# Expert tiles that are sure to be full, listed early and begun beside the finishing steps of the last batch

**Profile.** The page is one execution under the profiler, slowest core; times in us unless marked ns, Lnnn a source line. Parts: engine busy times, 40 slices in busy tenths (PEclk is TensorE's granted clock), DMA queues, the critical chain, the costliest instruction groups (busy, mean ns, idle before and its releaser), DMA issues.

```text
span 1074.1 us, 32328 instructions
## 1 busy us (share of the span) xinstructions
PE 1009.1 (94%) x10544; PEld 755.5 (70%) x10545; DVE 772.0 (72%) x2100; ACT 769.7 (72%) x1088; POOL 222.2 (21%) x310
## 2 busy tenths in 40 slices
PE   4899999999999999999999999999999999499980
PEld 3677777777777777777777777777777765399980
DVE  4877777777777777777777777788777876344433
ACT  2788888888888888888888888888888886144430
POOL 3301111111111111111111111111111112155554
PEclk8899999999999999999999999999999999699995
DMA  7545555555555555555555555555555554122216
GB/s 216 181 159 173 174 169 171 171 179 179 179 179 179 179 179 179 179 179 179 179 175 172 177 171 174 171 176 175 176 177 177 178 163 147 29 70 63 64 46 183
DMA packets 156606, 172.71 MB, mean 161 GB/s; under 512 B 48618, under 2 KB 100846, under 8 KB 156574
## 3 DMA queue, kind: packets, MB, share of 16 engines
q1 hardware_dynamic: 150526, 165.26, 47.5%
q0 software_dynamic: 4896, 6.63, 2.0%
q10 hardware_dynamic: 1152, 0.41, 0.2%
HBM read 36.83 MB, written 22.08 MB: 55 GB/s over the span
## 4 chain that ended last, share of the span: by engine, by line
PE 91%; DMA 2%; SPq 2%; ACT 1%; issue 1%; DVE 1%; POOL 0%; ACTq 0%; POOLq 0%; DVEq 0%
PE scores L735 31%; PE o_sum L747 27%; PE scratch L672 8%; PE scratch L661 7%; PE scores L855 5%; PE scores L866 5%; PE scratch L657 4%; PE scratch L708 1%; SPq L535 1%; ACT probs L972 1%; PE scratch L713 1%; DMA q_rep<-q_parts 1%; PE scratch L666 1%; PE scratch L729 1%; DMA xT_and_ctx<-expert_outputs 1%
## 5 line engine op out<-in xcount | busy, mean ns | idle before, releaser
L972 ACT ACTIVATE probs<-scores 128x800 f32<-128x800 f32 (+1 forms) x640 | 604.9, 973 | 110.6 <-PE scores L735 104.2
L1118 DVE TENSOR_SCALAR probs<-probs 128x800 f32<-128x800 f32 (+1 forms) x640 | 410.9, 663 | 63.0 <-ACT probs L972 55.8
L735 PE MATMUL scores<-q_stack,k_stack 128*128 128x400 f32 x1536 | 427.9, 385 | 8.6 <-DMA q_stack<-q_rep 5.7
L735 PEld LDWEIGHTS scores<-q_stack,k_stack 128*128 128x128 f32 x1536 | 248.3, 190 | 111.4 <-issue 52.8
L747 PE MATMUL o_sum<-probs,v_both 128*17 128x200 f32 x6144 | 309.6, 334 | 0.0
L747 PEld LDWEIGHTS o_sum<-probs,v_both 128*17 128x17 f32 x6144 | 154.7, 97 | 123.3 <-issue 47.5
L617 POOL DMA_INDIRECT expert_rows<-rows,row_atu x64 | 75.2, 1175 | 464.2 <-DVE row_atu L1215 235.9
L672 PE MATMUL scratch<-w_turned,ctxT 128*128 128x128 f32 x768 | 102.0, 276 | 0.0
L672 PEld LDWEIGHTS scratch<-w_turned,ctxT 128*128 128x128 f32 x768 | 100.3, 192 | 0.2 <-DVE v_both L1055 0.2
L661 PE MATMUL scratch<-ctxT,w_turned 128*128 128x512 f32 x186 | 85.2, 567 | 0.0
L1055 DVE COPY v_both<-scratch 128x512 f32<-128x512 f32 x93 | 63.8, 686 | 10.8 <-PE scratch L672 10.8
(11 more groups left out here) (146 smaller groups left out, 750.5 us busy)
## 6 DMA issues: line engine op xcount, KB each, us to landing
k_stack<-k_hi SPq DMA_DIRECT2D x192, 256.0 KB, 2.7
k_stack<-k_lo SPq DMA_DIRECT2D x192, 256.0 KB, 2.7
expert_rows<-fill SPq DMA_DIRECT2D x32, 406.2 KB
xT_and_ctx<-in_ctx_dram SPq DMA_DIRECT2D x16, 704.0 KB
ctx_nat<-in_ctx_dram SPq DMA_DIRECT2D x16, 704.0 KB
q_rep<-q_parts SPq DMA_DIRECT2D x124, 50.0 KB, 1.9
q_stack<-q_rep SPq DMA_DIRECT2D x124, 50.0 KB
v_both<-expert_rows SPq DMA_DIRECT2D x57, 65.0 KB, 1.8
```

The costliest lines, as they stand in the source:

```text
L735: last = nc.tensor.matmul(score_banks(c)[:, m, :], k_stack[p][:, g, t * P:(t + 1) * P], q_stack[p][:, g, :, :], start=True, stop=True)
L972: nc.scalar.activation(probs_of(c), score_banks(c), ACT.Exp, scale=SCALE).then_inc(exp_ready, 1)
L1118: nc.vector.tensor_scalar(chunk, chunk, LOW, HIGH, ALU.max, ALU.min).then_inc(probs_ready, 1)
```

**Old kernel.**

| what | value |
|---|---|
| time, median of 3 runs | 1077.06 us (1076.58 to 1077.75) |
| time of the profiled execution | 1075.98 us |
| its span in the profile | 1074.1 us |
| PE busy | 1009.1 us (94%) |
| DVE busy | 772.0 us (72%) |
| ACT busy | 769.7 us (72%) |
| PE matmuls of the expert tiles, L855 and L866 | 62.5 and 61.7 us |

**Task.**

```python
# x (32, 100, 128), ctx (32, 1444, 128), 16 heads of 8, 8 experts, top 2, hidden 512, all float32
def attention(Q, K, V, mask):
    q, k, v = heads(Q @ W_q.T), heads(K @ W_k.T), heads(V @ W_v.T)
    scores = clip(einsum('bhqd,bhkd->bhqk', q, k) / sqrt(8), -50, 50)
    e = exp(scores)
    attn = e / sum(e, -1)
    return merge(einsum('bhqk,bhkd->bhqd', attn, v)) @ W_o.T

def ffn(x):
    probs = softmax(einsum('bnd,de->bne', x, gate_w))
    top_p, top_i = top_k(probs, 2)
    comb = sum(one_hot(top_i, 8) * (top_p / sum(top_p))[..., None], axis=2)
    h = gelu_tanh(einsum('bnd,edf->benf', x, w1))
    return einsum('bne,bend->bnd', comb, einsum('benf,efd->bend', h, w2))

x = x + attention(layernorm(x), ctx, ctx, mask)
return x + ffn(layernorm(x))
```

**Change tried.** A first table of 32 tiles is worked out on VectorE in six parts during the chunks of batch 31, from the counts that stand after batch 29. It lists only tiles that the rows of batches 0 to 29 fill wholly. SyncE loads the first eight of them once the rows of those batches are scattered and the values of batch 30 are weighed. In batch 31 the values of tiles 8 to 10 are weighed in chunks 18 and 19. The expert tiles begin behind the last values, and each finishing step of batch 31 follows a certain tile on each engine (FINISH_AFTER); the table of the 25 other tiles is worked out after tiles 11 to 14. The second tile's turned rows go to o_sum's bank. The first 16 tiles are written out, where it was 8. ScalarE's second share, an exp, comes after tile 9, between gelus.

```diff
@@ -91,7 +91,9 @@
     NT = (TOP * B * SQ + E * (P - 1)) // P
-    assert (NT - 1) % NB == 0 and CAP % P == 0
+    SURE = (TOP * (B - 2) * SQ - E * (P - 1)) // P // NB * NB
+    FIRST_TILES = 2 * NB
+    assert (NT - 1) % NB == 0 and CAP % P == 0 and FIRST_TILES < SURE < NT - 1
     assert sum(UNITS) == TILES * GROUPS and 2 * RING_UNITS == TILES * GROUPS
@@ -121,6 +123,9 @@
     PROJECTED, GATED = [STEP_AT[STEPS.index((name, 0))] for name in ("project", "gate")]
+    SURE_TABLE_AT = (1, 2, 3, 6, 7, 8)
+    FINISH_AFTER = {"heads": 1, "queries": 3, "project": 4, "tokens": 7, "gate": 8, "rank": 10}
+    LEFT_TABLE_AFTER = (11, 12, 13, 14)
     def scratch_step(b, n):
@@ -151,6 +156,9 @@
         return max(c for c in range(CHUNKS) if FIRST_UNIT[c] <= unit)
+
+    LAST_HALF_AT = [at if at < CHUNKS else max(chunk_of(h // 2 * GROUPS + GROUPS - 1) + 1,
+                                               max(a for a in HALF_AT if a < CHUNKS)) for h, at in enumerate(HALF_AT)]
     def last_tile_under(c):
...
@@ -281,7 +292,7 @@
         y_in = [scores[:, 2 + n, 0:D] for n in range(2)]
-        turned_in = [scores[:, 4, 0:P], scratch[:, 0, 0:P]]
+        turned_in = [scores[:, 4, 0:P], o_sum[:, 0:P]]
         x_loaded = [sem(f"x_loaded{h}") for h in range(len(X_PARTS))]
@@ -509,8 +520,9 @@
                              ).then_inc(w_experts_loaded, 16)
-            sp.wait_ge(rows_sent, 16 * TOP * B)
+            sp.wait_ge(rows_sent, 16 * TOP * (B - 2))
             sp.wait_ge(spare_rows_filled, 16)
+            sp.wait_ge(pv_done, HALVES * (B - 1))
             sp.wait_ge(table_ready, 1)
@@ -521,7 +533,12 @@
                 load_tile(t, t)
-            with sp.Fori(1, NT // NB) as i:
+            with sp.Fori(1, SURE // NB) as i:
+                for n in range(NB):
+                    load_tile(NB * i + n, n)
+            sp.wait_ge(rows_sent, 16 * TOP * B)
+            sp.wait_ge(table_ready, 3)
+            with sp.Fori(SURE // NB, NT // NB) as i:
                 for n in range(NB):
...
@@ -643,7 +657,13 @@
                 ).then_inc(y_sent[n], 16)
-            with pool.Fori(0, NT // NB) as i:
+            for t in range(FIRST_TILES):
+                if t == FINISH_AFTER["project"]:
+                    invert_deviation(B - 1)
+                if t == FINISH_AFTER["rank"]:
+                    route(B - 1)
+                send(t, t % NB)
+            with pool.Fori(FIRST_TILES // NB, NT // NB) as i:
                 for n in range(NB):
@@ -806,7 +826,7 @@
                     for h in range(HALVES):
-                        if HALF_AT[h] == c:
+                        if (LAST_HALF_AT if last_one else HALF_AT)[h] == c:
                             pe.wait_ge(probs_ready, CHUNKS * b + chunk_of(h // 2 * GROUPS + GROUPS - 1) + 1)
@@ -825,16 +845,21 @@
             attend(B // 2 - 1, 1, B - 1, True)
-            for h in range(HALVES):
-                if HALF_AT[h] >= CHUNKS:
-                    pe.wait_ge(probs_ready, CHUNKS * (B - 1) + chunk_of(h // 2 * GROUPS + GROUPS - 1) + 1)
-                    weigh_values(1, h)
-            for n, (name, k) in enumerate(FINISH):
-                into_scratch(name, k, None, None, B - 1, scratch_use(B - 1, len(FINISH) + n),
-                             scratch_use(B - 1, len(FINISH) + FINISH.index(NEEDS[name, k])) if (name, k) in NEEDS else None)
-
-
-            all_emptied(pe, B - 1, 2 * len(FINISH))
+            def last_values():
+
+                for h in range(HALVES):
+                    if LAST_HALF_AT[h] >= CHUNKS:
+                        pe.wait_ge(probs_ready, CHUNKS * (B - 1) + chunk_of(h // 2 * GROUPS + GROUPS - 1) + 1)
+                        weigh_values(1, h)
+
+            def finish_after(t):
+
+                for n, (name, k) in enumerate(FINISH):
+                    if FINISH_AFTER[name] == t:
+                        into_scratch(name, k, None, None, B - 1, scratch_use(B - 1, len(FINISH) + n),
+                                     scratch_use(B - 1, len(FINISH) + FINISH.index(NEEDS[name, k])) if (name, k) in NEEDS else None)
+
+            pe.wait_ge(exp_ready, CHUNKS * B)
             pe.wait_ge(table_ready, 2)
@@ -878,9 +903,18 @@
                     down(t - 1, (n - 1) % NB)
-            for n in range(NB):
-                tile(n, n, 0)
-            with pe.Fori(1, NT // NB) as i:
+            last_values()
+            up(0, 0)
+            pe.wait_ge(o_taken, B)
+            turn_tile(1, 1, 0)
+            for t in range(1, FIRST_TILES):
+                tile(t, t % NB, t // NB)
+                finish_after(t)
+            with pe.Fori(FIRST_TILES // NB, SURE // NB) as i:
+                for n in range(NB):
+                    tile(NB * i + n, n, i)
+            pe.wait_ge(table_ready, 4)
+            with pe.Fori(SURE // NB, NT // NB) as i:
                 for n in range(NB):
@@ -982,11 +1016,14 @@
             attend(B - 1)
-            for n, (name, k) in enumerate(FINISH):
-                take(name, k, None, B - 1, scratch_step(B - 1, len(FINISH) + n), scratch_use(B - 1, len(FINISH) + n)[0])
-            second_share(B - 1)
-
-            nc.scalar.activation(warm[:], gate_diff[:], ACT.Gelu_apprx_tanh)
+            def finish_after(t):
+
+                for n, (name, k) in enumerate(FINISH):
+                    if FINISH_AFTER[name] == t:
+                        take(name, k, None, B - 1, scratch_step(B - 1, len(FINISH) + n),
+                             scratch_use(B - 1, len(FINISH) + n)[0])
+                if FINISH_AFTER["gate"] + 1 == t:
+                    second_share(B - 1)
             def take_tile(t, n):
@@ -1009,9 +1046,13 @@
                 gelu(t, n)
-            for n in range(NB):
-                tile(n, n)
-            with act.Fori(1, NT // NB) as i:
+            nc.scalar.activation(warm[:], half[:, 0:1], ACT.Gelu_apprx_tanh)
+            gelu(0, 0)
+            take_tile(1, 1)
+            for t in range(1, FIRST_TILES):
+                tile(t, t % NB)
+                finish_after(t)
+            with act.Fori(FIRST_TILES // NB, NT // NB) as i:
                 for n in range(NB):
@@ -1245,6 +1286,93 @@
                         pick(b - 1)
+                    if isinstance(b, int) and b == B - 1 and c in SURE_TABLE_AT:
+                        sure_table(SURE_TABLE_AT.index(c))
+
+            step = 0
+
+            def chain(ins):
+
+                nonlocal step
+                step += 1
+                ins.then_inc(table_step, 1)
+                dve.wait_ge(table_step, step)
+
+            def tiles_in(rounded_by):
+
+                chain(nc.vector.scalar_tensor_tensor(out=tiles_i[:], in0=base[0:1, :], scalar=float(rounded_by),
+                                                     in1=first_row[:], op0=ALU.add, op1=ALU.subtract))
+                chain(nc.vector.tensor_scalar(tiles_s[:], tiles_i[:], int(math.log2(P)), None, ALU.arith_shift_right))
+                chain(nc.vector.tensor_copy(tiles_of[:], tiles_s[:]))
+
+            def add_up(src):
+
+                nonlocal step
+                for n, shift in enumerate((1, 2, 4)):
+                    dst = ends[n % 2]
+                    nc.vector.tensor_copy(dst[:, 0:shift], src[:, 0:shift]).then_inc(table_step, 1)
+                    step += 1
+                    chain(nc.vector.tensor_tensor(dst[:, shift:E], src[:, shift:E], src[:, 0:E - shift], ALU.add))
+                    src = dst
+                return src
+
+            def find_passed(total, count):
+
+                passed, passed_unused = [marks[:, n, 0:count * E].rearrange("q (t e) -> q t e", e=E) for n in range(2)]
+                chain(nc.vector.tensor_tensor(passed, total[:].unsqueeze(1).broadcast_to([1, count, E]),
+                                              tile_no[:, 0:count].unsqueeze(2).broadcast_to([1, count, E]), ALU.is_le))
+                chain(nc.vector.tensor_tensor(passed_unused, passed, unused[:].unsqueeze(1).broadcast_to([1, count, E]),
+                                              ALU.mult))
+
+            def fill_table(first, count, first_row_done):
+
+                passed, passed_unused = [marks[:, n, 0:count * E].rearrange("q (t e) -> q t e", e=E) for n in range(2)]
+                chain(nc.vector.tensor_reduce(tile_skipped[:, 0:count], passed_unused, AX.X, ALU.add))
+                if first_row_done is None:
+                    chain(nc.vector.tensor_tensor(tile_row[:, 0:count], tile_no[:, 0:count], tile_skipped[:, 0:count],
+                                                  ALU.add))
+                else:
+                    chain(nc.vector.scalar_tensor_tensor(out=tile_row[:, 0:count], in0=tile_no[:, 0:count],
+                                                         scalar=first_row_done, in1=tile_skipped[:, 0:count],
+                                                         op0=ALU.add, op1=ALU.add))
+                nc.vector.tensor_scalar(table[:, 1, first:first + count], tile_row[:, 0:count], float(P), float(E * CAP),
```

(80 more changed lines are left out.)

**Effect.** The edit saved 1.5% of the run time.

The changed kernel takes 1060.54 us (median of 4 runs, 1059.52 to 1061.39), the kernel before 1077.20 us in the same comparison: ratio 0.9847, 95% interval 0.9832 to 0.9862, 16.7 us less. The profiled execution took 1060.88 us (before 1075.98), its span is 1059.0 us (before 1074.1).

A forecast was written before the change was run, and what follows sets the result against it. TensorE was taken as bound by a serial chain ahead of the expert tiles: 20.8 + 2.4 = 23.2 us to win, 5.7 us returned, net 17.5 us, so 1077.1 - 17.5 = 1059.6 us, range 1056 to 1065 us.

The forecast's parts named there:

- The main cause: Between the last weighted values and the expert tiles, TensorE is bound by a serial chain, not work; at most 23.2 us goes.
- The gap and the clock: Ahead of the first hidden product 20.8 us can go, and 2.4 us from the first three products at the 0.5 clock.
- The start of the tiles: Tile 0 starts right behind the last values; tile 1 then waits about 1.2 us.
- filling up: Tile 1 must wait for the copy of o_sum, the first gelu and its own turn: about 1.2 us comes back.
- The finishing steps' own matmuls: TensorE still does batch 31's finishing matmuls, 3.0 us in the old gap; at full clock 2.0 us comes back.
- ScalarE's two more table loads: Among the tiles, two more table changes of 1.28 us each, partly hidden in ScalarE's idle time: about 1 us shows.
- The finishing steps and the second table on VectorE: Among the tiles, project, rank and the table's add-up exceed one tile's slack (1.1 us a tile): about 1.5 us comes back.
- the strongest rival: Finishing steps hold up each of the first 16 tiles 1.3 us, clock falls: about 1080 us; chance of slower 0.03.

**Why the prediction was right, and where its sum was not.**

The forecast was 1059.6 us, the kernel took 1060.54 us. The main cause stands as forecast: TensorE was held by a chain of small steps and loads, not by work, and the chain was taken off its path. The first hidden product of the expert tiles came 26.4 us behind the last chunk's scores, and comes 6.8 us behind them now. With the finishing steps put back ahead of the tiles and only the early table kept the kernel took 1072.53 us: 12.0 us of the gain are the steps laid beside the tiles, with the clock's part in them, and 4.6 us the early table and loads.

- **The gap and the clock.** The forecast had 20.8 us to be won between the last values and the first hidden product, and 2.4 us because the first three products of the tiles ran at half speed behind it. Right. The gap is 0.5 us now, and the first products take 0.9 to 1.15 us instead of 1.7. With other matmuls put into its idle stretch in the kernel before, TensorE ran that kernel's tile stage in 107.2 instead of 109.2 us, so the clock alone is 2.0 us. The Trainium skill (TensorE: Matmul & The Clock Gate, "What's actually happening") says that the throttled clock is the default and that activity releases it. The trace agrees: 0.50 granted before in 920 to 930 us, where TensorE was busy 0.86 of 10 us, and 1.00 in the same stretch after the change, where it was busy 9.63 us.
- **The start of the tiles.** The forecast left out that the last values could end later. They did: they end 6.3 us behind the last chunk's scores instead of 5.6 us, and 0.5 us more pass until the first hidden product. VectorE works in order, batch 30's rank stands ahead of the last clip in its list, and rank's matmuls now come behind 56 value matmuls. With the values put back to their old place the start was 0.9 us earlier. The first tiles then lost 1.36 us to filling up (each step of a tile waits for the one before), put at 1.2 us.
- **The finishing steps' own matmuls, put at 2.0 us.** They are 1.22 us at full clock, wedged between products that ran before and after them.
- **ScalarE's two more table loads (gelu to exp and back), put at 1 us.** Nothing that shows. Without the exp, and so without the loads, the kernel took 1060.52 us and the tiles there kept their length to 0.06 us. The loads themselves are 1.28 us each in the trace, which is what the Trainium skill (ScalarE: Activation LUTs, "What ACT_TABLE_LOAD costs") gives for the load alone. The Trainium skill adds there a drain that makes a switch 2.66 us in all; here the exp starts 0.02 us behind the load's end, so the measurement has 1.28 us and no more. The loads lie in a wait that VectorE sets: with the weights copied two tiles ahead they come to show, by about 0.5 us.
- **The finishing steps and the second table on VectorE, put at 1.5 us.** This is the step that failed, by size: 0.87 + 1.1 + 2.8 = 4.8 us. The forecast took all of VectorE's idle time, 1.1 us a tile, as spare. These rows of the timeline after the change, from a stretch with nothing added, show what is spare:

```profile
970.73 0.35 DVE L1416 TENSOR_SCALAR ctx_nat<-scores,v_both 128x128 f32<-128x128 f32 x1 [0.55 <-PE scores L891]
...
971.58 0.43 DVE L1403 COPY ctxT<-xT_and_ctx 128x512 f32 x1 [0.51 <-issue]
...
972.53 1.06 PE L880 MATMUL scores<-ctxT 128*128 128x128 f32 x8
```

The weights of the product at 972.53 us are copied by 972.01 us, so 0.5 us is spare. Another 0.5 us ahead of the copy is put down to issue and to no other engine, and it grew to 0.85 us behind a chain of tiny operations. With two weight buffers, VectorE can't lay up a lead, so spreading the second table's parts over more tiles changed nothing (1060.92 us), while copying the weights two tiles ahead, with four buffers, took 3.3 us out of the first 18 tiles and brought the kernel to 1057.76 us.
- **The way the forecast could have failed.** It named as the strongest rival that each of the first 16 tiles is held up by 1.3 us and the clock falls. The tiles were held up, by 0.4 us on the mean (7.4 us over 17 steps), and the clock stayed at 1.00.

In sum 5.7 us were forecast to come back. Counted in the trace it was 1.7 us ahead of the tiles (the first hidden product starts at 912.84 us, where the last values of the kernel before ended at 911.18 us) and 7.4 us in them, 9.0 of 23.2 us. The terms for ScalarE and for the matmuls were too high by 1.8 us and hid part of the 3.3 us that VectorE's was too low. That leaves 14.2 us, where the profiled spans differ by 15.1 us. The difference is mostly in the yardstick: 7.4 us is counted against steady steps of 1.895 us, and the kernel before did not keep these either (its 15 steps from tile 2 to 17 took 28.95 us, 0.5 us more). The later 38 steps took 72.8 us instead of 73.1.

The medians differ by 16.7 us. The 1.6 us between that and the spans is scatter of single executions: the profiled one of the kernel before took 1075.98 us, 1.2 us less than its median, and the profiled one after took 1060.88 us, 0.3 us more. Also 0.46 of the 1.7 us ahead of the tiles stood already where the last chunk's scores start, a point that lay anywhere from 905.4 to 907.1 us in the profiled executions. So the chain was rightly seen, and that the number came within 1 us is in part luck: a term more than three times too small met two that were too large, and a comparison of medians that came out 1.6 us above that of the traces.

**What to carry to other kernels.**

Read the gap ahead of a stage as a chain with its start and end, and ask which links need the data of the last step and which only stand behind it in an engine's list; here 32 of 57 tiles needed nothing of the last two batches. When small steps are laid between tiles, the slack of an engine is the time from the end of its last product for the next tile to the start of the user of that product, not its idle share; with two buffers it starts anew in every tile. And in engines that work in order, moving bulk work forward also moves back what stands behind it.

**What had not been expected of the hardware.**

- The copy whose source is chosen by a loaded number starts 0.5 us behind the operation ahead of it where that one had itself waited for TensorE (0.49 to 0.51 us in the steady tiles), 0.77 to 0.85 us behind the first three parts of the second table, which are chains of dependent operations of 0.13 to 0.39 us, 0.59 us behind its fourth part, and 0.17 us where VectorE was behind and waited for nothing (the copy at 945.39 us with the table's parts spread out). That the loading of the number stands in this time is argued from the code, not shown.
- A switch of ScalarE's table between gelu and exp in the middle of a stream took 1.28 us and nothing more: in the kernel after, the load runs from 933.75 us and the exp starts at 935.05 us.

```profile
933.75 1.28 ACT L964 ACT_TABLE_LOAD   x1
...
935.05 0.20 ACT L964 ACTIVATE gate_exp<-gate_diff 100x1 f32<-100x1 f32 x1
...
935.42 1.28 ACT L1039 ACT_TABLE_LOAD   x1
```
